# A two-layer local-attention kernel: the order of the operations within a step is changed

## The diff under test

The same operations run in every step, in another order on four engines. On ScalarE the block gelu(0), gelu(1), gelu(2) has only squares and copies in between, and the first return to the exp tables, with the ln and exp of the norms behind it, is gone from there; the norms of tile 1 move to the start of the next step. On TensorE project_k and project_q of tile 2 go between the feed-forward's hidden pieces, project_v(2) ahead of weigh(2, 0), and turn_scores(3, 1) behind project_v(3); turn_o(3) and weigh_hidden come earlier, and the step's end is moved to behind weigh(s, 0, 0). VectorE and GpSimd are ordered to match. In the diff the waits on semaphores, which follow the order, are cut out.

```diff
@@ step of GpSimd
+ inverse_norms(s - 1, 1)
+ normalise(s - 1, 1)
+ add_turns(s - 1, 2)
  rest_of_o(s - 2, 2)
- add_turns(s - 1, 2)
  rest_of_o(s - 2, 3)
  inverse_norms(s - 1, 2)
  normalise(s - 1, 2)
...
  add_turns(s, 0)
  inverse_norms(s, 0)
  normalise(s, 0)
+ add_turns(s, 1)
+ rest_of_gated(s - 2, 0)
  rest_of_o(s - 1, 0)
- add_turns(s, 1)
+ rest_of_gated(s - 2, 1)
  rest_of_o(s - 1, 1)
- rest_of_gated(s - 2, 0)
- rest_of_gated(s - 2, 1)
- inverse_norms(s, 1)
- normalise(s, 1)
  rest_of_gated(s - 2, 2)
@@ step of ScalarE
+ log_norms(s - 1, 1)
+ copy_o(s - 2, 2)
+ copy_v(s - 1, 3)
+ first_norms(s - 1, 1)
  copy_o(s - 2, 3)
+ round_o(s - 2, 2)
+ square(s - 1, 3, 1)
+ exp(s - 1, 0, 0)
+ exp(s - 1, 0, 1)
+ copy_k(s - 1, 1)
+ log_norms(s - 1, 2)
+ first_norms(s - 1, 2)
  round_o(s - 2, 3)
- copy_k(s - 1, 1)
- square(s - 1, 3, 1)
- exp(s - 1, 0, 1)
- exp(s - 1, 0, 0)
  square(s - 1, 3, 0)
  split_rounded(s, layer)
- copy_k(s - 1, 2)
- log_norms(s - 1, 3)
- first_norms(s - 1, 3)
+ copy_o(s - 1, 0)
+ exp(s - 1, 1, 0)
+ exp(s - 1, 1, 1)
  copy_h2(s - 2)
  square(s, 0, 0)
- exp(s - 1, 1, 0)
+ copy_k(s - 1, 2)
+ round_o(s - 1, 0)
  square(s, 0, 1)
- exp(s - 1, 1, 1)
+ log_norms(s - 1, 3)
  copy_v(s, 0)
- copy_o(s - 1, 0)
+ first_norms(s - 1, 3)
  layernorm(s - 2)
+ copy_o(s - 1, 1)
  round_hn(s - 2)
- round_o(s - 1, 0)
  copy_v(s, 1)
+ exp(s - 1, 2, 1)
+ copy_k(s - 1, 3)
+ exp(s - 1, 2, 0)
  square(s, 1, 1)
  log_norms(s, 0)
- copy_k(s - 1, 3)
+ square(s, 1, 0)
  first_norms(s, 0)
- square(s, 1, 0)
- copy_o(s - 1, 1)
- exp(s - 1, 2, 0)
- exp(s - 1, 2, 1)
  gelu(s - 2, layer, 0)
- round_o(s - 1, 1)
+ square(s, 2, 1)
  gelu(s - 2, layer, 1)
  round_gated(s - 2, 0)
- act.preload_act_table_set(EXP_TABLES)
- log_norms(s, 1)
- first_norms(s, 1)
- square(s, 2, 1)
- copy_k(s, 0)
+ round_o(s - 1, 1)
+ square(s, 2, 0)
  copy_v(s, 2)
  round_gated(s - 2, 1)
- square(s, 2, 0)
+ copy_k(s, 0)
  gelu(s - 2, layer, 2)
  act.preload_act_table_set(EXP_TABLES)
  exp(s - 1, 3, 0)
  exp(s - 1, 3, 1)
  round_gated(s - 2, 2)
- copy_o(s - 1, 2)
- round_o(s - 1, 2)
- copy_v(s, 3)
- log_norms(s, 2)
- first_norms(s, 2)
@@ step of VectorE
- rotate(s - 1, 3, layer, 1)
- weighed_mean(s - 1, 0, 1)
+ add_to_x(s - 2, layer)
  sum_squares(s - 1, 3)
- maxima(s - 1, 1, 0)
- rotate(s - 1, 3, layer, 0)
- maxima(s - 1, 1, 1)
- clip(s - 1, 3)
- subtract(s - 1, 1, 0)
- add_to_x(s - 2, layer)
- subtract(s - 1, 1, 1)
- weighed_mean(s - 1, 0, 0)
  copy_q(s - 1, 2)
  statistics(s - 2)
+ clip(s - 1, 3)
  variances(s - 2)
  rotate(s, 0, layer, 0)
+ weighed_mean(s - 1, 1, 1)
+ weighed_mean(s - 1, 1, 0)
+ maxima(s - 1, 2, 1)
  rotate(s, 0, layer, 1)
+ subtract(s - 1, 2, 1)
+ maxima(s - 1, 2, 0)
+ subtract(s - 1, 2, 0)
+ rest_of_hn(s - 2)
  sum_squares(s, 0)
- weighed_mean(s - 1, 1, 0)
- weighed_mean(s - 1, 1, 1)
- maxima(s - 1, 2, 1)
  clip(s, 0)
- rest_of_hn(s - 2)
- maxima(s - 1, 2, 0)
  copy_q(s - 1, 3)
- subtract(s - 1, 2, 0)
- subtract(s - 1, 2, 1)
  rotate(s, 1, layer, 1)
  rotate(s, 1, layer, 0)
  sum_squares(s, 1)
  gated_values(s - 2, layer, 0)
  weighed_mean(s - 1, 2, 1)
+ maxima(s - 1, 3, 0)
  clip(s, 1)
+ gated_values(s - 2, layer, 1)
+ subtract(s - 1, 3, 0)
  maxima(s - 1, 3, 1)
- gated_values(s - 2, layer, 1)
+ copy_q(s, 0)
+ weighed_mean(s - 1, 2, 0)
  subtract(s - 1, 3, 1)
- maxima(s - 1, 3, 0)
- rotate(s, 2, layer, 1)
- copy_q(s, 0)
- subtract(s - 1, 3, 0)
- weighed_mean(s - 1, 2, 0)
  gated_values(s - 2, layer, 2)
  sum_squares(s, 2)
- rotate(s, 2, layer, 0)
+ rotate(s, 2, layer, 1)
  weighed_mean(s - 1, 3, 0)
  weighed_mean(s - 1, 3, 1)
- clip(s, 2)
+ rotate(s, 2, layer, 0)
  maxima(s, 0, 0)
- copy_q(s, 1)
  maxima(s, 0, 1)
  subtract(s, 0, 0)
+ subtract(s, 0, 1)
  add_ffn(s - 2, layer)
- subtract(s, 0, 1)
+ clip(s, 2)
+ copy_q(s, 1)
+ weighed_mean(s, 0, 0)
  add_result(s - 2, layer)
+ rotate(s, 3, layer, 1)
+ maxima(s, 1, 1)
+ weighed_mean(s, 0, 1)
+ maxima(s, 1, 0)
+ subtract(s, 1, 1)
+ subtract(s, 1, 0)
+ rotate(s, 3, layer, 0)
@@ step of TensorE
- turn_scores(s - 1, 0, 0)
- turn_scores(s - 1, 0, 1)
+ scores(s - 1, 1)
...
+ weigh(s - 1, 0, 1)
...
  project_q(s - 1, 3, layer)
...
- weigh(s - 1, 0, 1)
- scores(s - 1, 1)
...
  project_out(s - 2, layer, (0,))
  project_out(s - 2, layer, (1, 2, 3))
...
- weigh(s - 1, 0, 0)
...
- turn_q(s - 1, 2)
...
+ turn_o(s - 1, 0)
...
  turn_k(s - 1, 2)
+ turn_scores(s - 1, 1, 0)
+ turn_scores(s - 1, 1, 1)
...
+ turn_q(s - 1, 2)
+ turn_h2(s - 2)
...
  project_q(s, 0, layer)
- turn_h2(s - 2)
...
  project_k(s, 0, layer)
- turn_scores(s - 1, 1, 0)
- turn_scores(s - 1, 1, 1)
...
  project_v(s, 0, layer)
...
- turn_o(s - 1, 0)
...
  weigh(s - 1, 1, 0)
...
  weigh(s - 1, 1, 1)
  scores(s - 1, 2)
...
+ turn_o(s - 1, 1)
...
  project_v(s, 1, layer)
...
  turn_hn(s - 2)
...
  project_k(s, 1, layer)
...
- turn_q(s - 1, 3)
+ turn_scores(s - 1, 2, 1)
...
  turn_k(s - 1, 3)
...
+ turn_q(s - 1, 3)
+ turn_scores(s - 1, 2, 0)
...
  hidden(s - 2, layer, 0, 1)
...
- turn_o(s - 1, 1)
- turn_scores(s - 1, 2, 0)
- turn_scores(s - 1, 2, 1)
...
- hidden(s - 2, layer, 0, 0)
...
- weigh(s - 1, 2, 0)
...
  weigh(s - 1, 2, 1)
  scores(s - 1, 3)
...
+ project_k(s, 2, layer)
...
+ hidden(s - 2, layer, 0, 0)
...
  hidden(s - 2, layer, 1, 1)
...
+ project_q(s, 2, layer)
...
  hidden(s - 2, layer, 1, 0)
...
- project_k(s, 2, layer)
...
+ project_v(s, 2, layer)
...
+ weigh(s - 1, 2, 0)
...
+ turn_q(s, 0)
...
  turn_k(s, 0)
...
- project_v(s, 2, layer)
...
- turn_q(s, 0)
...
- project_q(s, 2, layer)
...
  hidden(s - 2, layer, 2, 1)
- turn_scores(s - 1, 3, 1)
...
  project_v(s, 3, layer)
+ turn_scores(s - 1, 3, 1)
...
  weigh(s - 1, 3, 1)
  scores(s, 0)
...
+ turn_o(s - 1, 3)
...
+ weigh_hidden(s - 2, layer)
...
+ project_k(s, 3, layer)
+ turn_scores(s, 0, 0)
...
  turn_q(s, 1)
...
- weigh_hidden(s - 2, layer)
...
- turn_o(s - 1, 3)
+ turn_scores(s, 0, 1)
...
  turn_k(s, 1)
...
- project_k(s, 3, layer)
...
+ weigh(s, 0, 0)
...
```

More of the change, by code:

```diff
@@ L1295, in step @@
         def step(s, layer):
-            turn_scores(s - 1, 0, 0)
-            turn_scores(s - 1, 0, 1)
+            scores(s - 1, 1)
+            after_tile(pe, kT_ready, s - 1, 1)
+            weigh(s - 1, 0, 1)
             if layer_of(s - 3, layer) == 1:
@@ L1301, in step @@
             project_q(s - 1, 3, layer)
-            after_tile(pe, kT_ready, s - 1, 1)
-            weigh(s - 1, 0, 1)
-            scores(s - 1, 1)
             after_step(pe, ffn_done, s - 3)
@@ L1309, in step @@
             project_out(s - 2, layer, (1, 2, 3))
[L1310 to L1314, removed]
-            weigh(s - 1, 0, 0)
-            after_tile(pe, oT_ready, s - 2, 3)
-            if isinstance(s, int):
-                after_tile(pe, qT_ready, s - 1, 1)
-            turn_q(s - 1, 2)
+            after_tile(pe, qT_ready, s - 1, 1)
+            turn_o(s - 1, 0)
             after_tile(pe, o_ready[1], s - 1, 0)
             turn_k(s - 1, 2)
+            turn_scores(s - 1, 1, 0)
+            turn_scores(s - 1, 1, 1)
+            after_tile(pe, oT_ready, s - 1, 0)
+            turn_q(s - 1, 2)
+            turn_h2(s - 2)
             after_tile(pe, rot_done[0], s - 1, 3)
@@ L1357, in step @@
             project_v(s, 0, layer)
-            after_tile(pe, qT_ready, s - 1, 2)
-            turn_o(s - 1, 0)
             after_tile(pe, o_ready[0], s - 1, 0)
@@ L1364, in step @@
             scores(s - 1, 2)
+            after_tile(pe, qT_ready, s - 1, 2)
+            turn_o(s - 1, 1)
             after_tile(pe, v_copied, s, 0)
@@ L1377, in step @@
             project_k(s, 1, layer)
-            after_tile(pe, oT_ready, s - 1, 0)
-            turn_q(s - 1, 3)
+            turn_scores(s - 1, 2, 1)
             after_tile(pe, o_ready[1], s - 1, 1)
             turn_k(s - 1, 3)
+            after_tile(pe, oT_ready, s - 1, 1)
+            turn_q(s - 1, 3)
+            turn_scores(s - 1, 2, 0)
             after_step(pe, hn_lo_ready, s - 2)
@@ L1391, in step @@
             hidden(s - 2, layer, 0, 1)
-            after_tile(pe, qT_ready, s - 1, 3)
-            turn_o(s - 1, 1)
-            turn_scores(s - 1, 2, 0)
-            turn_scores(s - 1, 2, 1)
-            after_tile(pe, oT_ready, s - 1, 1)
+            after_tile(pe, kT_ready, s - 1, 3)
+            weigh(s - 1, 2, 1)
+            scores(s - 1, 3)
+            after_tile(pe, rot_done[1], s, 1)
+            project_k(s, 2, layer)
+            after_tile(pe, qT_ready, s - 1, 3)
+            if isinstance(s, int):
+                after_tile(pe, oT_ready, s - 1, 1)
+            if isinstance(s, int):
+                after_tile(pe, qT_ready, s - 1, 2)
+            if isinstance(s, int):
+                after_tile(pe, oT_ready, s - 1, 0)
+            if isinstance(s, int):
+                after_tile(pe, qT_ready, s - 1, 1)
+            if isinstance(s, int):
+                after_tile(pe, oT_ready, s - 2, 3)
+            hidden(s - 2, layer, 0, 0)
+            after_step(pe, gelu_ready[0], s - 2)
+            hidden(s - 2, layer, 1, 1)
+            after_tile(pe, rot_done[0], s, 1)
```

(59 more changed lines are left out.)

## What the kernel has to compute

```python
def layer(x, wqkv, qs, ksc, wo, lg, lb, w1, b1, w2, b2):
    h = shift_token(x)                      # half of the features from the token before
    q, k, v = split(h @ wqkv, 3)            # 8 heads of 64
    q, k = rotary_xpos(l2norm(q) * qs, l2norm(k) * ksc)
    o = local_attention(q, k, v)            # window 64, softmax over 128 keys
    x = x + o @ wo
    h = layernorm(shift_token(x)) * lg + lb
    a, g = split(h @ w1 + b1, 2)            # 341 each
    return x + (a * gelu(g)) @ w2 + b2
x = layer_norm(u)
out = u + state_space(x) + layer(layer(x, *weights[0]), *weights[1])
```

## The kernel as it stood

| | before |
|---|---|
| median of three runs | 1492.03 us |
| the profiled execution: its time | 1492.87 us |
| its span | 1491.1 us |
| TensorE busy (matmul) | 1333.2 us, 89% |
| VectorE busy | 1286.9 us, 86% |
| GpSimd busy | 1081.7 us, 73% |
| ScalarE busy | 1034.0 us, 69% |
| chain that ended last | TensorE 62%, ScalarE 13%, issue 10%, VectorE 3%, GpSimd 2% |

### One profiled run, no edit

The page is one execution under the profiler, slowest core; times in us unless marked ns, Lnnn a source line. Parts: engine busy times, 40 slices in busy tenths (PEclk is TensorE's granted clock), DMA queues, the critical chain, the costliest instruction groups (busy, mean ns, idle before and its releaser), DMA issues.

```text
span 1491.1 us, 41860 instructions
## 1 busy us (share of the span) xinstructions
PE 1333.2 (89%) x14296; PEld 1030.9 (69%) x14296; DVE 1286.9 (86%) x2594; ACT 1034.0 (69%) x1968; POOL 1081.7 (73%) x1212
## 2 busy tenths in 40 slices
PE   4657899999999999999999999999999999999974
PEld 2435777777777777777777777777777777777753
DVE  6765989999989888899999999999999999999962
ACT  4664677777777777877777777777776677768763
POOL 3474777777777778777777777877777777787741
PEclk9877999999999999999999999999999999999996
DMA  5312111101101101110111111111111111011100
GB/s 158 114 42 54 26 27 26 25 18 25 21 21 23 22 18 25 25 25 21 21 22 27 23 30 26 39 39 39 36 34 35 39 35 28 25 39 39 39 15 22
DMA packets 158418, 50.91 MB, mean 34 GB/s; under 512 B 122803, under 2 KB 157598, under 8 KB 158366
## 3 DMA queue, kind: packets, MB, share of 16 engines
q1 hardware_dynamic: 149918, 46.03, 13.0%
q10 hardware_dynamic: 8448, 4.20, 0.9%
HBM read 12.46 MB, written 8.39 MB: 14 GB/s over the span
## 4 chain that ended last, share of the span: by engine, by line
PE 62%; ACT 13%; issue 10%; DVE 3%; POOL 2%; ACTq 0%; DVEq 0%; POOLq 0%
PE p_s L1203 7%; PE p_s L1213 5%; PE p_o L1224 5%; PE p_k L1224 4%; PE p_t L1165 4%; PE p_s L1195 3%; ACT L921 3%; PE p_v L1247 2%; ACT g_hi L884 2%; PE p_t L1230 2%; PE p_k L1174 2%; PE p_q L1230 2%; PE p_v L1249 2%; PE p_v L1248 2%; PE p_q L1143 2%
## 5 line engine op out<-in xcount | busy, mean ns | idle before, releaser
L700 POOL TENSOR_TENSOR qk_n<-rot 128x1024 f32<-128x1024 f32 x128 | 306.2, 2392 | 37.3 <-DVE rot L952 37.3
L709 POOL TENSOR_TENSOR qk_n<-qk_n,rn 128x1024 f32<-128x1024 f32 x128 | 243.9, 1905 | 10.0
L717 POOL TENSOR_TENSOR oT_lo<-oT,oT_hi 128x512 fp32r<-128x512 f32 x128 | 164.3, 1283 | 44.3 <-ACT oT_hi L827 44.3
L804 ACT COPY kT<-p_k 128x512 f32<-128x512 f32 x128 | 75.0, 586 | 168.7 <-PE p_k L1174 168.6
L952 DVE TENSOR_TENSOR rot<-p_key,turns 128x1024 f32<-128x1024 f32 x128 | 156.0, 1219 | 38.1 <-ACT sq L788 34.9
L983 DVE TENSOR_REDUCE mx<-p_s 128x4 f32<-128x512 f32 x256 | 174.6, 682 | 7.3 <-PE p_s L1203 7.3
L990 DVE TENSOR_TENSOR below<-p_s,mx 128x512 f32<-128x512 f32 x256 | 172.0, 683 | 2.0
L952 DVE TENSOR_TENSOR rot<-p_q,turns 128x1024 f32<-128x1024 f32 x128 | 154.8, 1209 | 4.5 <-ACT sq L788 4.5
L962 DVE TENSOR_REDUCE ss<-sq 128x16 f32<-128x1024 f32 x128 | 154.8, 1209 | 0.6 <-ACT sq L788 0.6
L812 ACT ACTIVATE probs<-p_s 128x512 f32<-128x512 f32 x256 | 143.1, 599 | 15.3 <-PE p_s L1213 13.4
L1213 PE MATMUL p_s<-ident,below 128*128 128x128 f32 x1024 | 142.5, 274 | 6.6 <-DVE below L990 6.6
(11 more groups left out here) (187 smaller groups left out, 4117.8 us busy)
## 6 DMA issues: line engine op xcount, KB each, us to landing
v_mix<-v_own SPq DMA_DIRECT2D x224, 128.0 KB, 2.6
u<-in_u SPq DMA_DIRECT2D x16, 256.0 KB, 3.0
first_sums<-u ACTq DMA_DIRECT2D x16, 256.0 KB, 2.3
acc<-first_sums SPq DMA_DIRECT2D x16, 256.0 KB, 3.0
out<-acc SPq DMA_DIRECT2D x16, 256.0 KB, 2.7
wqkv_raw<-in_wqkv SPq DMA_DIRECT2D x2, 768.0 KB
w_raw<-in_w SPq DMA_DIRECT2D x2, 341.0 KB
wo_raw<-in_wo SPq DMA_DIRECT2D x2, 256.0 KB
```

The lines of the kernel that those rows point to most:

```text
L700: nc.gpsimd.tensor_tensor(qk_n[:, r % 2].rearrange("p a (h d) -> p a h d", h=2), rot[:, 0].rearrange("p a (h d) -> p a h d", h=2), rot_swa ...
L709: nc.gpsimd.tensor_tensor(qk_n[:, r % 2], qk_n[:, r % 2], rn[:, r % 2].unsqueeze(2).to_broadcast([P, 2 * HEADS, DH]), ALU.mult).then_inc(q ...
L717: nc.gpsimd.tensor_tensor(oT_lo[:, :, at], oT[:, r % 2], oT_hi[:, :, at].bitcast(F32), ALU.subtract).then_inc(o_lo_ready, 1)
```

## A guess before measuring

The prediction took TensorE, busy 376.69 of 400 us, to set the time in the loop. Of a ceiling of about 60 us it took 38 us as won and gave back 12, net 26 us: 1466 us, range 1438 to 1496 us.

## Timing with the edit

Faster: a run takes 5.5% less time than it did.

The kernel after takes 1410.49 us, the median of four runs (1409.3 to 1410.72), against 1492.18 us before (the median of four, with one run more than in the table ahead of the prediction); the ratio is 0.9448, with a 95% interval of 0.943 to 0.9465. It is faster by 5.5%, or 81.7 us. The profiled execution has a span of 1408.7 us.

The account below looks back on a forecast made before the run.

Parts of the forecast that it names:

- three waits on ScalarE: TensorE's recurring waits once a step, 22.8, 13.1 and 13.0 us over 26 steps, together 1.88 us a step.
- The third wait: TensorE's wait on the value copy, behind the line 921 table reload and norms; both were to leave that place.
- the ceiling of 60 us: Most that removing TensorE's three recurring waits on ScalarE could win over 32 steps, at 1.88 us a step.
- The discount: Taking only two thirds of the roughly 60 us ceiling as won, about 1.2 us a step or 38 us.
- 12 us given back for new waits: Loss set against the gain: GpSimd normalises tile 1 just ahead of the turns needing it, and VectorE has little slack.
- The other side: Late tile 1 normalisation and longer VectorE tail hold TensorE 2.3 us a step, giving about 1505 us; chance of slower 0.21.

## Looking back

### Why the forecast had the direction right and the size too small

**The main cause.** Two of four table loads a step, 2 x 1.283 us, stood on ScalarE between the second gelu and exp of the last tile, where TensorE waited for the third gelu, for the copied values and for exp. With the two loads put back into the otherwise new kernel it took 1481.3 us instead of 1410.5; with them taken out of the otherwise old kernel it took 1443.7 instead of 1491.7. So the loads are worth 71 us in the new order and 48 us in the old one, but only 17 us there (1474.6 us) when the norms that move with them are put behind both exp instead of ahead of them. The order alone, with four loads, is worth 10 us, and on top of two loads 33 us. A pair of loads added to the changed kernel where ScalarE is idle left it at 1413.8 us, so what counted was their place. The loads and the order need each other: what the loads give up, the order must catch.

**TensorE sets the time, and its three waits on ScalarE can go: held.** The waits, for the copied values, for exp and for the third gelu, were 1.88 us a step, and the trace of the kernel after lists none of them. That the loads feed them was shown by putting the loads back into the new order: the same three waits return, 1.72 us a step. VectorE, busy 388.36 of 400 us after the change, is now close behind TensorE at 394.11.

**The third wait, on the value copy, sits behind the reload and the norms: held.** In the old order, with the reload gone and the norms moved, it is no longer listed, with TensorE's order untouched.

**Two thirds of the ceiling of 60 us taken as won, about 1.2 us a step or 38 us: this is the step that failed.** The measured gain is 2.68 us a step (period 41.32 to 38.64 us), more than the whole ceiling of 1.88 us a step that had been drawn from the three listed waits. The discount had no row behind it, and the ceiling was too low. The windows view over whole steps shows where the gain lies: 26 steps of the kernel before, 23 of the new order with the two loads put back, and 25 of the kernel after (length, then TensorE's busy time):

```profile
291.40:1365.70 1074.30, 1014.77 (x11358) 795.09 (x11358) 975.54 (x1806) 779.53 (x1482) 833.16 (x936) 1.00 0.12 28
333.70:1271.80 938.10, 888.24 (x10045) 719.07 (x10045) 865.05 (x1597) 690.53 (x1311) 736.33 (x829) 1.00 0.13 28
324.60:1290.50 965.90, 953.02 (x10926) 781.40 (x10925) 940.43 (x1738) 685.85 (x1377) 799.19 (x901) 1.00 0.14 31
```

A step of the kernel before has 39.03 us of TensorE busy and 2.29 idle, one of the kernel after 38.12 and 0.52, for the same 437 matmuls. So 1.77 us of the gain came from idle time and 0.91 us from what counted as busy, for which the forecast had no term. In the new order with the loads put back it is 38.62 busy and 2.17 idle: the two loads bring 1.65 us of idle and 0.50 us of busy time, the order 0.13 and 0.41 us. The order's 0.41 us was not traced to its pieces. The loads' 0.50 us can be seen at two of the waits. TensorE's timeline of one step in the new order with the loads put back (start, duration, idle before):

```profile
695.40 0.60 PE L1174 MATMUL p_k<-ident,qk_n 128*128 128x128 f32 x4
696.61 0.48 PE L1273 MATMUL p_v<-hn_hi,w_lo 128*113 128x512 f32 x1 [0.61 <-ACT v_own L797]
...
698.11 0.60 PE L1213 MATMUL p_s<-ident,below 128*128 128x128 f32 x4
699.62 0.50 PE L1143 MATMUL p_v<-wqkv_lo,h_hi 128*128 128x512 f32 x1 [0.92 <-ACT h_tok L875]
```

and in the kernel after:

```profile
707.40 0.60 PE L1173 MATMUL p_k<-ident,qk_n 128*128 128x128 f32 x4
707.75 0.47 PE L1272 MATMUL p_v<-hn_hi,w_lo 128*113 128x512 f32 x1
...
709.22 0.60 PE L1212 MATMUL p_s<-ident,below 128*128 128x128 f32 x4
709.58 0.48 PE L1142 MATMUL p_v<-wqkv_lo,h_hi 128*128 128x512 f32 x1
```

From start to start it is 1.21 against 0.35 us and 1.51 against 0.36 us: 0.86 and 1.15 us more, for listed waits of 0.61 and 0.92 us. Where TensorE does not wait, the second piece starts before the first one's records end; where it waits, this overlap is lost, and the 0.25 and 0.23 us stand in the busy time. So here a stall cost more than the wait that is listed for it, and a ceiling drawn from listed waits was too low.

**12 us given back for new waits, GpSimd's late normalisation first: wrong in place, and near in size by luck.** The waits that the kernel after lists are 0.39 us a step, 12 us over 32 steps, but on copied keys and on the attention's output, none on GpSimd's normalisation; the forecast's 12 us was worked out from no row.

**The other side, where the late normalisation and a longer VectorE tail hold TensorE for 2.3 us a step: not so in this order.** The mechanism is real. In the old order, with the two loads gone and the norms behind both exp, TensorE waited 1.64 us a step for the normalised q, and the kernel took 1474.6 us. The changed order turns that q only after it has weighed the hidden values and projected k. With that end of the step given to the old order the wait is gone, at 1435.4 us.

What stays open: which of the other moves brings the last 25 us, from 1435.4 to 1410.5 us.

### What to carry to other kernels

Here a table load cost what it delayed, not what it lasted: the same pair took about 3 us (not resolved) where ScalarE was idle and 71 us between gelu and exp with TensorE waiting. When a load is dropped by moving its functions, ask first what then comes later, and put other work in front of its reader; in the old order with two loads the placing of two small activations of 0.22 us each decided 31 us (1443.7 against 1474.6). To size what a waiting TensorE can win back, start from all its idle time, and allow for what the waits add to its busy time (here 0.50 us a step beside 1.65 us of idle), not from the listed waits alone.

### What the runs showed of the hardware that was not expected

A switch of tables was the load and little more. In the timeline of the kernel before, the square ahead of the third gelu ends at 700.17 + 0.62 = 700.79 us, the load runs from 700.81 to 702.09, and gelu starts at 702.11: 1.32 us from end to start. The Trainium skill, "ScalarE: Activation LUTs", section "What ACT_TABLE_LOAD costs", gives about 1283 ns for the load, which the trace has to the nanosecond, and a drain of about 1380 ns beside it, 2.66 us for every switch. No such drain is seen here; by that figure two loads a step over 32 steps would be an estimated 170 us, twice what the whole change brought, and the measurement decides. The same page, section "Rules for kernel authors", says to do all functions of one table set before switching; the runs agree for the gelu block, where a pair of switches cost 71 us, but not for the place where ScalarE was idle: there a pair more left the period of a step at 38.63 us, against 38.64 without it.
